# Seven score units of the second task move from the last turn of the token stage into its drain

## The edit

Of the 8 units that the last turn (n = 15) had at `tokens1`, `tokens2` and `tokens3` (3, 2, 3), one stays at `tokens1`. Four go to the spot `projected` of turn 16 and three to its spot `second`; both spots exist in the code before and were empty.

```diff
-        counts = {FIRST: (0, 2, 2, 1), FIRST + 2: (2, 2, 0, 2), FIRST + 7: (1, 1, 0, 2), BLOCKS - 1: (0, 3, 2, 3)}
+        counts = {FIRST: (0, 2, 2, 1), FIRST + 2: (2, 2, 0, 2), FIRST + 7: (1, 1, 0, 2), BLOCKS - 1: (0, 1, 0, 0)}
         turned_at = {FIRST + 3: 0, FIRST + 5: 1, FIRST + 8: 2, BLOCKS - 1: 3}
         for n in range(FIRST, BLOCKS):
             for c, count in enumerate(counts.get(n, (2, 2, 2, 1))):
                 at(n, f"tokens{c}", count, turned_at.get(n) if c == 0 else None)
+        at(BLOCKS, "projected", 4)
+        at(BLOCKS, "second", 3)
         assert made[0] == len(first_units)
```

## The computation

```python
h = tok(x)                                   # (4, 2048) ids -> 4 x 2048 x 256
h = h + linear_attn(layernorm(h))            # hedgehog features exp(y), exp(-y); causal; rms; @ Wo.T
x = layernorm(h)
for e in range(4):                           # 512 tokens each, m = 256 >> e
    xn = layernorm(x_e) * norm_w + norm_b
    q_e, k_e, v_e = (xn[..., :m] @ w[:, :m].T + b for w, b in ((q_w, q_b), (k_w, k_b), (v_w, v_b)))
attn = softmax(q @ k.T * 256 ** -0.5, axis=-1)   # 8 heads, 2048 x 2048
h = h + x_e + (attn @ v)_e[:, :m] @ o_w[:m, :m].T + o_b[:m]
```

## The kernel as it stood

| | before |
|---|---|
| median of 3 runs | 1588.2 us |
| the profiled execution's own time | 1592.63 us |
| its span | 1590.6 us |
| mean granted TensorE clock | 0.972 of full |
| TensorE (PE) busy | 1510.7 us, 95% |
| VectorE (DVE) busy | 1201.9 us, 76% |
| ScalarE (ACT) busy | 895.9 us, 56% |
| GpSimd (POOL) busy | 803.3 us, 51% |
| granted clock, 736 to 742 / 742 to 748 / 748 to 754 / 754 to 772 us | 0.58 / 0.50 / 0.78 / 0.50 |
| TensorE busy in 736 to 772 us | 13.1 of 36 us |

### One profiled run, no edit

How to read it: one execution, slowest core, us unless ns; L and a number is a source line. 1 busy time by engine, 2 the same in 40 slices (tenths; PEclk the granted TensorE clock), 3 DMA queues, 4 the chain that set the end, 5 groups by cost and what they waited for, 6 DMA issues and landing times.

```text
span 1590.6 us, 33271 instructions
## 1 busy us (share of the span) xinstructions
PE 1510.7 (95%) x13108; PEld 1009.2 (63%) x13108; DVE 1201.9 (76%) x2800; ACT 895.9 (56%) x1784; POOL 803.3 (51%) x366
## 2 busy tenths in 40 slices
PE   5999999999999999985799999999999999999997
PEld 5788887887888888774455455545555555455443
DVE  4577777888888888787578887887888788868841
ACT  4554555555555544442566665666666666656675
POOL 4021111211111100102598888878978898877895
PEclk9999999999999999997799999999999999989999
DMA  6013335333223222253576676476664856757343
GB/s 147 19 33 85 86 79 115 98 85 99 69 72 83 70 69 57 81 133 100 137 161 138 146 181 132 94 186 157 136 146 112 193 129 147 166 124 168 90 98 79
DMA packets 97195, 178.88 MB, mean 112 GB/s; under 512 B 26204, under 2 KB 60496, under 8 KB 85840
## 3 DMA queue, kind: packets, MB, share of 16 engines
q1 hardware_dynamic: 85088, 103.70, 24.5%
q0 software_dynamic: 11568, 73.01, 22.3%
q10 hardware_dynamic: 384, 0.03, 0.0%
HBM read 69.24 MB, written 45.35 MB: 72 GB/s over the span
## 4 chain that ended last, share of the span: by engine, by line
PE 49%; ACT 1%; DMA 0%; issue 0%; POOL 0%; DVE 0%; POOLq 0%; ACTq 0%; DVEq 0%
PE ab L1696 16%; PE ab L1633 14%; PE ab L1601 14%; PE ab L1661 2%; PE ab L1645 2%; PE ab L1615 1%; ACT probs L1761 1%; DMA probs<-probs 0%; PE ab L1608 0%; POOL prob_sum L1804 0%; ACT wide L1738 0%; DVE wide L1840 0%; DVE inv_rows L1846 0%; DVE o_out L1884 0%; DVE res L1861 0%
## 5 line engine op out<-in xcount | busy, mean ns | idle before, releaser
L1761 ACT ACTIVATE probs<-ab 128x512 f32<-128x512 f32 x960 | 498.2, 604 | 289.2 <-PE ab L1696 281.5
L1824 DVE TENSOR_REDUCE part_max<-ab 128x1 f32<-128x512 f32 x888 | 551.1, 682 | 123.1 <-PE ab L1601 122.0
L1804 POOL TENSOR_TENSOR prob_sum<-prob_sum,probs 128x2048 f32<-128x2048 f32 x117 | 544.3, 4652 | 51.7 <-ACT probs L1761 30.9
L1696 PE MATMUL ab<-qs,ks 98*128 98x512 f32 x960 | 402.9, 428 | 8.8 <-PEq L334 6.9
L1601 PE MATMUL ab<-ks,qs 96*128 96x512 f32 x888 | 360.9, 406 | 0.0
L1696 PEld LDWEIGHTS ab<-qs,ks 98*128 98x128 f32 x960 | 182.5, 191 | 225.0 <-ACT probs L1761 111.3
L1633 PE MATMUL ab<-probs,vs 128*32 128x512 f32 x1920 | 257.4, 608 | 0.0
L344 POOL TENSOR_SCALAR resid<-h,res_scale,shift 128x256 f32<-128x256 f32 x64 | 34.9, 558 | 402.8 <-DVE shift L1080 379.7
L1601 PEld LDWEIGHTS ab<-ks,qs 96*128 96x128 f32 x888 | 170.7, 192 | 36.7 <-DVE part_max L1824 8.9
L145 POOL DMA_INDIRECT emb<-in_emb,index x64 | 61.6, 963 | 229.3 <-PE tb L527 213.1
L616 PE MATMUL four<-feat_q,state 128*128 128x128 f32 x512 | 88.0, 295 | 10.3 <-DVE attn_t L1113 8.7
(11 more groups left out here) (208 smaller groups left out, 2593.7 us busy)
## 6 DMA issues: line engine op xcount, KB each, us to landing
probs<-probs POOLq DMA_DIRECT2D x59, 1024.0 KB, 7.0
ks<-scr_hi SPq DMA_DIRECT2D x76, 256.0 KB, 5.7
scr_hi<-hi SPq DMA_DIRECT2D x44, 256.0 KB, 3.0
scr_lo<-lo SPq DMA_DIRECT2D x44, 256.0 KB, 3.1
ks<-scr_lo SPq DMA_DIRECT2D x38, 256.0 KB, 6.2
vs<-scr_v SPq DMA_DIRECT2D x35, 256.0 KB, 6.7
scr_v<-v SPq DMA_DIRECT2D x16, 512.0 KB, 4.3
qs<-scr_hi SPq DMA_DIRECT2D x120, 64.0 KB, 5.9
```

What stands on the lines that cost most here:

```text
L1696: pe.matmul(out[:, :], ks[slot[load_of[g][j]]][0:NEG, kt * P:kt * P + P], qs[g % 3][0:NEG, j * 512:j * 512 + 512], start=True, stop=True)\
L1761: act.activation(probs[:, kt % RING, j * 512:j * 512 + 512], src[:, :], ACT.Exp, scale=SCALE).then_inc(sem("unit_emptied"), 1)
L1804: pool.tensor_tensor(acc, other, probs[:, kt % RING, :], ALU.add)\
L1824: dve.tensor_reduce(part_max[:, r % 2, qt, j:j + 1], max_bank[units(g, i) % 3][:, :], AX.X, ALU.max)\
```

## On the chip

The edit hardly moved the run time (-0.26%).

The changed kernel takes 1586.19 us (median of 19 runs, 1581.16 to 1591.01) beside 1591.56 us for the kernel before in 19 runs made with them. The ratio on record is 0.9974, 95% interval 0.9963 to 0.9986: faster by 0.26%, or 4.1 us (2.2 to 5.9); the two medians alone are 5.4 us apart. In a second session, 12 runs of the changed kernel beside 23 of the kernel before, the ratio was 0.9983 (0.9960 to 1.0006).

The account below looks back on a forecast made before the run. VectorE was taken to pace the last turn, then one dependent chain the drain. A drain beginning about 2.9 us earlier, less 0.8 us lost in it, gave net 2.1 us: 1586.1 us, between 1583.6 and 1589.2.

Parts of the forecast that it names:

- The last turn: Turn before the drain: with seven reductions fewer on VectorE, the drain was to begin about 2.9 us earlier.
- the delay in the drain: Three units behind the second normalisation were to hold VectorE and start the low part late: a loss of 0.8 us.
- that last spot: `tokens3` in turn 15: 1.87 us of reductions come off VectorE, with the gain put at 1.5 us.
- the values' products: At the end of turn 15: once the reductions are gone, these products end the turn, limiting the gain to 1.5 us.
- The first spot: `tokens1` in turn 15: two reductions go straight off VectorE's row of work, a gain of 1.2 us.
- The second spot: `tokens2` in turn 15: VectorE's masking must wait for TensorE's next chunk anyway, so only an estimated 0.15 us is gained.
- gapless: Turn 15: VectorE sets the pace, working nearly without a gap from the first unit's reduction to the rms at 737.90.
- The units behind the projection: Four in the drain: VectorE reduces them (2.5 us) while ScalarE and TensorE make normalised tokens and transposes; cost nothing.
- The rival: Thinner last turn keeps TensorE at the lower clock, products half as long again, gain eaten: 1590 us; no separate chance given.

## Review

### Why the prediction was right, and where its steps were not

The forecast was 1586.1 us, 2.1 us below the 1588.2 us of three early runs; 1586.19 us was measured. That near hit is partly luck. Of 19 runs the unchanged kernel's median was 1591.56 us, and by the ratio the gain is 4.1 us (2.2 to 5.9), in a second session of 12 runs 2.7 us. The direction held, and so did the mechanism where it was largest, at the end of the last turn.

The sum is luck too. From VectorE's addition of the projection's first half in the last turn to the attention stage's first row maxima, the means of two profiles of each kernel are 2.3 us apart. That is close to the 2.1 forecast, but it is made of other terms. The last turn gave 1.7 us where 2.9 were forecast, and the delay in the drain took 0.9 where 0.8 were forecast, so the forecast's own terms leave 0.8 us. The other 1.5 us are in stretches that the forecast put at nothing, where TensorE got the higher clock earlier.

**The main cause: VectorE has less to do in the last turn, at its end above all.** From the last state update to `rms`, which opens the drain, the two profiles of before take 7.46 and 7.57 us and the two of after 5.72 and 5.71. With only the three units of that last spot moved it is 5.72 us as well, and the kernel ran at 1586.18 us, ratio 0.9969 (0.9947 to 0.9991). The forecast put this term at 1.5 us; it is 1.8. VectorE is busy there for 6.95 of 7.46 us before and 5.20 of 5.72 after, so nearly all of the three reductions' 1.87 us came off, and the values' products did not hold it up as feared.

**The first spot: forecast 1.2 us, measured about 0.2.** This is the term that came out wrong: "at the first spot two reductions, 1.2 us, go straight off VectorE's row of work". They do, as long as the second task's keys arrive as they did before; in both profiles of after they came later. The unit that stayed is the first that reads these keys, and it waited for them before the change too. The two that were taken away stood behind it. TensorE sat idle before it for 1.83 and 0.95 us in the two profiles of after, against 0.32 and 0.52 before, and the projection's second half stood behind it. So the two additions of the projection are 3.99 and 3.10 us apart, against 3.64 and 3.85. In the kernel without the seven units, which has the same instructions up to there, the same single unit waited for 0.43 us and the distance was 2.58 us, the forecast gain of 1.2; with all eight units gone from the turn it was 1.68 us. The late keys go back to a slower row of DMA issues, shown in the last section, and why it was slow in just these two profiles is open. The Trainium skill, "PSUM — Partial Sum Buffer", section "Engine vs sequencer instructions", says that matmuls start and complete in program order; the trace agrees, as the projection's products start 0.3 us after that of the unit (712.83 and 713.13).

**The second spot: forecast 0.15 us, measured 0.13.** In the profiles where both chunks ran at the higher clock, the two state updates around it are 7.21 and 7.20 us apart before, 7.07 after. Two reductions of 0.65 us each bought that little because VectorE had idle time there in either case: it was busy for 5.25 of the 7.21 us before and for 4.25 of the 7.07 after. So its row of work is not as gapless as the forecast had it: from the first unit's reduction to `rms` it was busy for 21.05 of 24.67 us before. In the second profile of after TensorE was at the lower level for part of it, and it took 8.44 us, which is where the average of the last turn loses most.

**The drain: forecast a loss of 0.8 us, measured 0.89.** From the last `shift` of the second normalisation to the low part of its tokens it is 4.37 us in all kernels with nothing at the spot behind the second normalisation, and 5.26 us in all three profiles with three units there. The units behind the projection cost nothing, as forecast, five no more than four. About half of the loss comes back: from that `shift` to the attention stage's first row maxima it is 25.5 us with the three units and 25.0 in the three other profiles whose clock rose as early in the drain. The clock's next rise did not move with the delay. The first score product shortened by it starts 20.4 us after the `shift` in all six, so the delayed stage spent less of its start at the lower level.

**What the forecast left out: 0.7 us of the drain and 0.8 of the attention stage's first products.** `rms` to the end of the second normalisation's statistics took 18.2 and 18.1 us before and 17.4 and 17.5 after; the attention stage's first row maxima came 10.4 and 10.2 us after its start before, 9.5 and 9.5 after. Both go with TensorE's granted clock, which reached the higher level (2.4 GHz, from 1.2) earlier. In the drain it left 0.50 at 750.6 us in the first profile of before, 5.6 us after the projection's first product, and at 745.9 us in that of after, 3.6 us after it. The products moved into the drain are not the cause of the first: the rise is ahead of them, and with seven such products added to the unchanged kernel the ratio was 0.9999 (0.9976 to 1.0021), although there too the stretch took 17.4 us. That kernel has the same instructions as the unchanged one up to the rise. Why both profiles of the unchanged kernel had the late rise, and none of the six others, was not found.

**The rival.** "The thinner last turn leaves TensorE at the lower clock level for longer" was to give 1590 us. A slower stretch of that kind is in the traces: in the second profile of after the two last state updates are 8.44 us apart and not 7.07, with all eight units gone 9.06. But the unchanged last turn has it too: with the seven idle products added behind it, the last two steps of the turn took 7.58 and 8.17 us, against 7.2 and 7.5. And over the whole stretch the change remained 2.3 us ahead on average (2.2 and 2.4). The time of 1590 us did not come; whether the thinner turn makes such a spell more likely, eight profiles do not tell.

**What stays open.** The traces show 2.3 us up to the attention stage's first row maxima; the first result says 4.1 (2.2 to 5.9), the second session 2.7 (-1.0 to 6.4). The intervals allow them to be the same. In the second session the changed kernel's 12 runs had a mean granted clock of 0.9730 and the 35 of the unchanged one 0.9721, and their mean times are 3.2 us apart; over 66 runs of the unchanged kernel 0.001 of that clock goes with an estimated 1.2 us, so about 1.1 us of the difference may go with the clock. The part of the run after that point, which has the same instructions in both kernels, took 809.0 and 810.2 us in the profiles of before and 806.6 and 806.5 in those of after. But it took 805.4 with the unchanged last turn and seven idle products added, and 808.9 with the last spot's three units moved alone. It was not shown that the change has a hand in it. Nor does the whole time confirm the sum where it should be greatest: with the seven units left out the stretch to the attention stage was 4.5 us shorter than before, yet the ratio was 1.0001 (0.9972 to 1.0030), whose lower end is just 4.5 us.

### What to carry to other kernels

Where one engine fills a stage's last turn and the next stage hangs on a chain that hops between engines, work that others can spare goes into that chain's gaps, but behind an instruction that the chain's next step awaits anyway: here four or five reductions beside ScalarE's normalisation were free, and three that came up when the chain needed VectorE cost 0.89 us. Where a product in front of the relieved work reads freshly loaded data and already waits for it, if only for 0.3 us, whatever delays that data moves the chain one for one, and can hide the gain (here 1.2 us of it). And when the expected gain is a thousandth of the time, compare stretches within traces of several executions, term by term: a sum that agrees can be made of other terms, as it was here. Whole times that spread by 10 to 18 us need dozens of runs.

### What the runs showed of the hardware

The same row of DMA issues from SyncE took longer in some profiles than in others with no change ahead of it. From the issue that copies the row maxima into `qs` to the first load of the second task's keys it was 7.8 to 7.9 us in six profiles, and 9.3 and 8.4 us in the two of after. It is one pair of issues that differs, the same in all: it took 1.76 to 1.84 us in the six, and 3.21 and 2.34 us in the two. In the first profile of after, and then of before:

```profile
701.41 0.42 SPq L392 DMA_DIRECT2D qs<-scr_lo  x1
701.88 3.21 SPq L392 DMA_DIRECT2D qs<-scr_hi  x2
705.13 0.43 SPq L392 DMA_DIRECT2D qs<-scr_lo  x1
...
706.99 0.42 SPq L398 DMA_DIRECT2D ks<-scr_hi  x1
```

```profile
703.28 1.76 SPq L390 DMA_DIRECT2D qs<-scr_hi  x2
...
706.93 0.42 SPq L396 DMA_DIRECT2D ks<-scr_hi  x1
```

In the first profile of after it ate the 1.41 us by which that execution was ahead of that of before at its start of the stretch (710.88 us). In the kernel with the seven units left out, whose instructions are the same up to there, the row took 7.85 us, so the change's code does not force it.

The granted clock does not follow the kernel's own work closely at this scale. In all eight profiles it fell to 0.50 (the lower level, 1.2 GHz) around TensorE's last products of the last turn, in some while they still ran. It came back to 1.00 during or just after the drain's projection and fell again in the pause for the statistics. It stayed at 0.50 into the attention stage, whose products of 512 columns took 0.63 us at first; the first shorter one started 4.4 to 6.5 us after the first of all, and then they took 0.40 us. In the last turn itself there was a spell at the lower level in seven of the eight profiles. It began 7 to 8 us after the addition of the projection's first half in six of them and 11 us after it in one, and lasted 3.4 to 6.8 us; the eighth, of the kernel without the seven units, had none. What decides whether and for how long it comes is not shown.
